# A graph network on Trainium2: the first weight of each stage moves behind the product with the adjacency matrix

## What was changed

Six things are changed together.

- The weights act on the products, (adj u) W1 and (adj x) W. Each chunk's sum is split into high and low, and W1 and W2 are both applied as three fp32r matmuls (`layer_1`, `layer_2`). W3 is applied in f32 with the chunk as the stationary side (`turning`), which leaves nodes on partitions; the bias b3, now along the free axis, is added by VectorE (`add_bias`) and ScalarE applies the activation twice, for the high part and for the whole.
- x is loaded with nodes on partitions and is split as loaded: no projection of x at the start, and no transposes, of `h` or of the last sums. gcn_W acts on the finished sums of the last product (`project`), so the last stage has four f32 matmuls per chunk where it had four transposes, and the adding of x and the layer norm follow on their output.
- The load and the split of x chunk c stand at visit 2c; before, chunk c+1 stood there.
- In each sweep the sums of three diagonal corners stay open in their PSUM banks (`OPENED`) until their band closes them, where before they were read into `part` and opened again. The last sweep's order is different too. Banks are given out by who is read first.
- `total` and `proj` have two buffers each; a wait for the whole chunk is in places a wait for its high part only.
- The stages stand further apart: W1 at +3 visits, W2 at +6, W3 at +8, ready at +10 (before: W2 +3, W3 +6, projection +8, ready +9), in the last product +4 for the projection (before: +2 for the transposes).

```diff
-LOWER_1, LAYER_2, LOWER_2, LAYER_3, PROJECT, P_LOWER = 1, 3, 4, 6, 8, 9
-ADD_X, TURN, ROOT, SCALE, NORMALIZE, NORM_P_LOWER = 7, 9, 10, 11, 12, 12
+SPLIT = ["uv_W1", "uv_W2", "vu_W1", "vu_W2"]
+FULL = ["uv_W3", "vu_W3", "gcn_W"]
+BIASES = ["uv_b1", "uv_b2", "vu_b1", "vu_b2"]
+SPREAD = ["uv_b3", "vu_b3"]
+
+
+LOWER_SUM, LAYER_1, LOWER_FIRST, LAYER_2, LAYER_3, ADD_BIAS, THIRD, P_LOWER = 1, 3, 4, 6, 8, 8, 9, 10
+MEASURE, ROOT, INVERT, NORMALIZE, NORM_P_LOWER = 10, 11, 12, 13, 14
+
+PROJECT, LAST_MEASURE, LAST_ROOT, LAST_INVERT, LAST_NORMALIZE = 4, 5, 6, 7, 8
 
 SPACING = [2] * NORMED + [4, 3]
 BETWEEN = 12
-LAST_TURN, LAST_MEASURE, LAST_ROOT, LAST_SCALE = 2, 2, 3, 4
...
-        for r in (1, 2, 3):
+            opened[r] = self.open(k, rows[r], goal)
+            self.one(rows[r], self.band([rows[r]]), opened[r])
+
+        for r in range(1, OPENED + 1):
+            corner(r, "finish")
+        corner(0, "finish")
+        self.one(rows[1], self.band(rows[:1]), opened[1])
+        for r in range(OPENED + 1, CHUNKS - 1):
             corner(r, "more")
-        corner(0, "finish")
-        self.one(rows[1], self.band(rows[:1]), self.open(k, rows[1], "finish"))
-        for r in (4, 5, 6):
-            corner(r, "more")
-        made = self.one(rows[2], self.band(rows[:2]), self.open(k, rows[2], "finish"))
+        made = self.one(rows[2], self.band(rows[:2]), opened[2])
         self.one(rows[1], self.band(rows[:1]), self.open(k + 1, rows[1], "keep"))
         second = self.open(k + 1, rows[2], "keep")
         for t in made:
             self.visit(t, second)
         for r in range(3, CHUNKS - 1):
-            first = self.open(k, rows[r], "finish")
+            first = opened[r] if r <= OPENED else self.open(k, rows[r], "finish")
...
+        opened = [self.open(LAST, rows[r], "finish") for r in range(1, OPENED + 1)]
+        for r in range(1, OPENED + 1):
+            self.one(rows[r], self.band(rows[1:r + 1]), opened[r - 1])
         self.one(rows[0], self.band(rows[:1]), self.open(LAST, rows[0], "finish"))
-        for r in range(1, CHUNKS - 1):
-            self.one(rows[r], self.band(rows[:r]), self.open(LAST, rows[r], "finish"))
+        for r in range(1, OPENED + 1):
+            self.one(rows[r], self.band(rows[:1]), opened[r - 1])
+            self.one(rows[OPENED + r], self.band(rows[:OPENED + r + 1]), self.open(LAST, rows[OPENED + r], "finish"))
...
+                s.read = max(s.read, self.chunks[-2].start + BETWEEN)
...
+            s.bank = min(range(BANKS), key=lambda b: -1 if holder[b] is None else self.sums[holder[b]].read)
...
-            load_x(0)
...
+            for t in range(len(tiles)):
+                if t % IN_BAND == 0 and t // IN_BAND < CHUNKS:
+                    load_x(t // IN_BAND)
                 load(t)
...
             def raise_x(c):
-                act.wait_ge(proj_done, c + 1)
-                nc.scalar.activation(p_high[0][:, blocks_of(c)], (proj, flip)[c % 2][:],
+                act.wait_ge(x_loaded[c], 16)
+                nc.scalar.activation(p_high[0][:, blocks_of(c)], resid[:, blocks_of(c)],
                                      ACT.Copy).then_inc(p_high_ready, 1)
...
+            def raise_sum(i):
+                wait_sum(i)
+                nc.scalar.activation(h_high[i % 2][:], summed(i)[:], ACT.Copy).then_inc(sum_raised, 1)
 
             def first_layer(i):
-                if i >= 2:
...
+                act.wait_ge(layer_1_done, i + 1)
+                if i >= 2 and plain(i - 2):
+                    act.wait_ge(p_low_ready, CHUNKS + i - 1)
+                bias = b[f"{way_of(i)}_b1"][:]
+                nc.scalar.activation(h_high[i % 2][:], layer[0][:], ACT.Prelu, bias=bias,
+                                     alpha=SLOPE).then_inc(first_raised, 1)
+                nc.scalar.activation(h[i % 2][:], layer[0][:], ACT.Prelu, bias=bias,
+                                     alpha=SLOPE).then_inc(first_ready, 1)
 
             def second_layer(i):
                 act.wait_ge(layer_2_done, i + 1)
-                rectify(layer[i % 2][:], b[f"{way_of(i)}_b2"][:], i).then_inc(second_ready, 1)
+                nc.scalar.activation(h[i % 2][:], layer[1][:], ACT.Prelu, bias=b[f"{way_of(i)}_b2"][:],
+                                     alpha=SLOPE).then_inc(second_ready, 1)
 
             def third_layer(i):
-                act.wait_ge(layer_3_done, i + 1)
...
+
+                act.wait_ge(biased, i + 1)
+                if plain(i):
+                    k, c = sum_of(i).product + 1, sum_of(i).chunk
+                    if k >= 2:
+                        act.wait_ge(visited, over_with(k - 2, c))
+                    nc.scalar.activation(p_high[k % 2][:, blocks_of(c)], h[i % 2][:], ACT.Prelu,
+                                         alpha=SLOPE).then_inc(p_high_ready, 1)
+                nc.scalar.activation(h[i % 2][:], h[i % 2][:], ACT.Prelu, alpha=SLOPE).then_inc(third_ready, 1)
...
+            def raise_normed(i):
+                c = sum_of(i).chunk
+                act.wait_ge(normed_ready, i - NORM + 1)
+                act.wait_ge(visited, over_with(LAST - 2, c))
+                nc.scalar.activation(p_high[LAST % 2][:, blocks_of(c)], resid[:, blocks_of(c)],
+                                     ACT.Copy).then_inc(p_high_ready, 1)
+
+            def take(i):
+                wait_sum(i)
+                act.wait_ge(proj_done, i - 1)
+                nc.scalar.activation(total[i % 2][:], acc[sum_of(i).bank][:], ACT.Copy).then_inc(taken, 1)
...
             for n in range(END):
-                if n % IN_BAND == 0 and n // IN_BAND + 1 < CHUNKS:
-                    raise_x(n // IN_BAND + 1)
-                if n == 2 * TILES // 3:
-                    split_weights()
+                if n % IN_BAND == 0 and n // IN_BAND < CHUNKS:
+                    raise_x(n // IN_BAND)
+                if n == TILES - 1:
+                    raise_weights()
                 for i, chunk in enumerate(chunks):
                     if layered(i):
                         if n == chunk.start:
+                            raise_sum(i)
+                        if n == chunk.start + LAYER_1:
                             first_layer(i)
                         if n == chunk.start + LAYER_2:
                             second_layer(i)
-                        if n == chunk.start + LAYER_3:
+                        if n == chunk.start + THIRD:
...
+            def lower_sum(i):
+                dve.wait_ge(sum_raised, i + 1)
+                nc.vector.tensor_tensor(h_low[i % 2][:], summed(i)[:], h_high[i % 2][:].bitcast(F32),
+                                        ALU.subtract).then_inc(sum_lowered, 1)
...
+            def add_bias(i):
+                dve.wait_ge(proj_done, i + 1)
+                nc.vector.tensor_tensor(
+                    h[i % 2][:].rearrange("p (j d) -> p j d", d=D), proj[i % 2][:].rearrange("p (j d) -> p j d", d=D),
+                    b_spread[f"{way_of(i)}_b3"][:].unsqueeze(1).to_broadcast([D, IN_CHUNK, D]),
+                    ALU.add).then_inc(biased, 1)
...
+            def measure(i):
+
+                if layered(i):
+                    dve.wait_ge(third_ready, i + 1)
+                    source = h[i % 2]
+                else:
+                    dve.wait_ge(proj_done, i + 1)
+                    source = proj[i % 2]
+                    dve.wait_ge(normed_ready, i - NORM)
+                    if i >= FINAL + 2:
+                        dve.wait_ge(out_stored[i % 2], 16 * ((i - FINAL) // 2))
+                nc.vector.tensor_tensor(h[i % 2][:], source[:], resid[:, blocks_of(sum_of(i).chunk)],
                                         ALU.add).then_inc(x_added, 1)
-
-            def measure(i, source):
+                dve.wait_ge(x_added, i - NORM + 1)
...
+            def with_high(target, name, i):
+                nc.tensor.matmul(target[:], w_low[name][:], h_high[i % 2][:], start=True, stop=False)
+                nc.tensor.matmul(target[:], w_high[name][:], h_high[i % 2][:], start=False, stop=False)
+
+            def with_low(target, name, i):
+                return nc.tensor.matmul(target[:], w_high[name][:], h_low[i % 2][:], start=False, stop=True)
+
+            def layer_1(i):
+                if i == 0:
+                    pe.wait_ge(w_low_ready, len(SPLIT))
+                pe.wait_ge(sum_raised, i + 1)
+                if i:
+                    pe.wait_ge(first_ready, i)
+                with_high(layer[0], f"{way_of(i)}_W1", i)
+                pe.wait_ge(sum_lowered, i + 1)
+                with_low(layer[0], f"{way_of(i)}_W1", i).then_inc(layer_1_done, 1)
+
+            def layer_2(i):
+                pe.wait_ge(first_raised, i + 1)
+                if i:
+                    pe.wait_ge(second_ready, i)
+                with_high(layer[1], f"{way_of(i)}_W2", i)
+                pe.wait_ge(first_lowered, i + 1)
+                with_low(layer[1], f"{way_of(i)}_W2", i).then_inc(layer_2_done, 1)
+
```

(111 more changed lines are left out.)

281 lines of the change are left out of this document (84 added, 197 removed).

## The program it belongs to

```python
def _mlp(x, W1, b1, W2, b2, W3, b3):
    a = leaky_relu                                  # slope 0.01
    x = a(x @ W1 + b1); x = a(x @ W2 + b2)
    return a(x @ W3 + b3)

u = x                                               # x: 4096 x 128, adj: 4096 x 4096, f32
for _ in range(3):
    v = _mlp(adj @ u, uv_W1, uv_b1, uv_W2, uv_b2, uv_W3, uv_b3)
    u = _mlp(adj @ v, vu_W1, vu_b1, vu_W2, vu_b2, vu_W3, vu_b3)
x = layernorm(x + v)                                # the last u is not used
x = layernorm(x + adj @ (x @ gcn_W))
```

## Baseline

| what | before |
|---|---|
| time, median of 3 runs | 1257.14 us (1254.93 to 1259.19) |
| the profiled execution: its time, and its span | 1257.98 us, 1256.2 us |
| TensorE (PE) busy | 1191.8 us, 95% |
| VectorE (DVE) busy | 744.6 us, 59% |
| ScalarE (ACT) busy | 690.8 us, 55% |
| granted TensorE clock, mean of the span | 0.982 |
| DMA | 265.63 MB, mean 211 GB/s |
| `total` of VectorE, 128x512 (L540) | 689 ns each |
| `h_high` of ScalarE from `total`, 128x512 (L404) | 724 ns each |
| `h_low` of VectorE, 128x512 (L545) | 688 ns each |
| `low`, the low part of a tile (L503) | 1221 ns each |

### Its profile

How to read it: one execution, slowest core, us unless ns; L and a number is a source line. 1 busy time by engine, 2 the same in 40 slices (tenths; PEclk the granted TensorE clock), 3 DMA queues, 4 the chain that set the end, 5 groups by cost and what they waited for, 6 DMA issues and landing times.

```text
span 1256.2 us, 14181 instructions
## 1 busy us (share of the span) xinstructions
PE 1191.8 (95%) x5298; PEld 970.8 (77%) x5298; DVE 744.6 (59%) x877; ACT 690.8 (55%) x867; POOL 10.8 (1%) x27
## 2 busy tenths in 40 slices
PE   6999999999899999899999999999989999996886
PEld 5888888887688888778888778888877888875665
DVE  5886545556645545844454765555475555667875
ACT  5776555455645444744444655454466554556664
POOL 2000000000000000000000000000000000000000
PEclk9999999999999999999999999999989999998998
DMA  9987665655555555754565655555573556567784
GB/s 328 307 310 265 235 225 204 235 201 200 187 175 176 183 186 199 264 179 145 175 210 201 235 179 174 188 193 169 206 261 105 184 168 218 183 205 273 265 302 162
DMA packets 73938, 265.63 MB, mean 211 GB/s; under 512 B 8496, under 2 KB 8624, under 8 KB 73872
## 3 DMA queue, kind: packets, MB, share of 16 engines
q1 hardware_dynamic: 73008, 262.77, 61.2%
q0 software_dynamic: 864, 1.97, 0.4%
HBM read 262.61 MB, written 2.10 MB: 211 GB/s over the span
## 4 chain that ended last, share of the span: by engine, by line
PE 70%; DVE 15%; ACT 8%; issue 4%; DMA 2%; ACTq 0%; SPq 0%; DVEq 0%
PE acc L732 61%; DVE low L503 10%; ACT high L380 5%; PE proj L648 3%; PE layer L664 2%; ACT h L405 2%; DMA raw<-adj_dram 2%; PE layer L666 1%; PE layer L665 1%; DVE h_low L550 1%; DVE h_low L545 1%; DVE total L540 1%; ACT h L452 1%; DVE part L529 1%; PE flip L692 0%
## 5 line engine op out<-in xcount | busy, mean ns | idle before, releaser
L503 DVE TENSOR_TENSOR low<-raw,high 128x1024 fp32r<-128x1024 f32 x496 | 592.0, 1221 | 317.0 <-ACT high L380 315.0
L732 PE MATMUL acc<-high,p_low 128*128 128x512 f32 x1536 | 610.4, 397 | 7.4 <-DVE low L503 2.9
L732 PE MATMUL acc<-low,p_high 128*128 128x512 f32 x1536 | 604.9, 394 | 0.0
L732 PE MATMUL acc<-high,p_high 128*128 128x512 f32 x1536 | 604.8, 394 | 0.0
L380 ACT ACTIVATE high<-raw 128x1024 fp32r<-128x1024 f32 x496 | 501.2, 1054 | 87.6 <-DMA raw<-adj_dram 73.1
L732 PEld LDWEIGHTS acc<-high,p_low 128*128 128x128 f32 x1536 | 293.2, 191 | 69.2 <-DVE low L503 5.5
L732 PEld LDWEIGHTS acc<-low,p_high 128*128 128x128 f32 x1536 | 292.2, 190 | 62.6
L732 PEld LDWEIGHTS acc<-high,p_high 128*128 128x128 f32 x1536 | 292.9, 191 | 60.7
L540 DVE TENSOR_TENSOR total<-acc,part 128x512 f32<-128x512 f32 x35 | 24.1, 689 | 89.0 <-PE acc L732 89.0
L404 ACT ACTIVATE h_high<-total,b_vu_b 128x512 fp32r<-128x512 f32 x14 | 10.1, 724 | 86.1 <-DVE total L540 86.1
L545 DVE TENSOR_TENSOR h_low<-h,h_high 128x512 fp32r<-128x512 f32 x40 | 27.5, 688 | 38.2 <-ACT h L405 38.2
(11 more groups left out here) (75 smaller groups left out, 457.7 us busy)
## 6 DMA issues: line engine op xcount, KB each, us to landing
raw<-adj_dram SPq DMA_DIRECT2D x496, 512.0 KB, 4.5
resid<-x_t_dram SPq DMA_DIRECT2D x8, 256.0 KB, 6.7
out_t_dram<-h POOLq DMA_DIRECT2D x6, 256.0 KB, 3.1
out_t_dram<-h SPq DMA_DIRECT2D x2, 256.0 KB, 3.2
w_vu_W<-vu_W_dram POOLq DMA_DIRECT2D x3, 64.0 KB, 5.9
w_uv_W<-uv_W_dram POOLq DMA_DIRECT2D x2, 64.0 KB, 5.3
w_uv_W<-uv_W_dram SPq DMA_DIRECT2D x1, 64.0 KB, 1.8
w_gcn_W<-gcn_W_dram POOLq DMA_DIRECT2D x1, 64.0 KB, 5.8
```

Of the source, the lines that this page charges most:

```text
L503: nc.vector.tensor_tensor(low[t % SLOTS][:], raw[t % RAWS][:], high[t % SLOTS][:].bitcast(F32), ALU.subtract).then_inc(low_ready, 1)
L732: done = nc.tensor.matmul(bank[:], p[parity][:, at:at + D], a[slot][:, columns], start=(n == s.opens and j == 0 and m == 0), stop=(n == s. ...
```

## Timing with the edit

Faster: a run takes 1.5% less time than it did.

The changed kernel takes 1238.08 us (median of 4 runs, 1237.48 to 1239.57) against 1257.66 us of the kernel before (4 runs): ratio 0.9848, 95% interval 0.9829 to 0.9868, 19.6 us faster. The spans of the two profiled executions are 1235.9 and 1256.2 us.

A forecast was written before the change was run, and what follows sets the result against it. The prediction took TensorE to bound the kernel, busy 194.57 of 200 us in the middle. Its terms, -15 -4 -8 +4 -9 +3 = -29 us, gave 1228 us, range 1206 to 1252.

The forecast's parts named there:

- Work stays, idle time goes: Whole kernel: almost all of TensorE's work is left, so the gain must come from its idle time and what follows.
- The middle, 15 us of waits and 4 us of transposes off: Middle: of 19.4 us of W2's waits on the first low part, 15 us go, and 4 us for transposes.
- The end, 8 us of waits off and 4 us of projections on: End: of 15.3 us of waits for the total, 8 us go; the f32 projections give 4 us back.
- The clock, 9 us: TensorE after waits: matmuls start 0.43 us apart instead of 0.223; with fewer waits 9 us come off.
- The start, 3 us on: Start: x chunk 1 is split behind tile 7, so DMA still paces the first row of tiles: 3 us on.
- The strongest rival: Start idles at low clock, about 15 us; ScalarE and VectorE lose their lead on tiles: about 1268 us, slower 0.11.

## Afterwards

### Why the prediction was right about the direction, and where its sum missed

**The cause of the outcome.** The kernel became 19.6 us faster (1257.7 to 1238.1 us) because TensorE stalls less for the small steps of a chunk in the plain sweeps and in the last one. From visit 16 to visit 568 that gave 21.5 us, in the last sweep 14.2 us. 16.4 us were lost again in 72 visits, mainly because the layer norm's last steps were moved two visits too far. With only these steps put back near (+9 to +12 instead of +10 to +14) the kernel took 1224.5 us. The forecast was 29 us, to 1228 us, and the gain was two thirds of it. By a mark of 2%, below which two kernels count as the same, a gain of 1.5% is too small to be called faster; the prediction gave that outcome 0.05 and faster 0.84.

**Work stays, idle time goes: right in the plain sweeps and the last one, not over the span.** The prediction said that TensorE's work would be nearly unchanged and that the gain would come from its idle time. A plain sweep has 881 instructions before and after, and took 202.2 and 196.7 us; idle time in it fell from 5.3 to 2.5 us, the busy time from 196.95 to 194.19 us. In the last sweep idle time fell from 20.9 to 10.8 us. But it rose from 10.9 to 19.3 us up to visit 16 and from 7.0 to 20.3 us in the layer norm stretch, so that over the span it is 64.4 us before and 65.4 us after.

**The middle, 15 us of waits and 4 us of transposes off: the waits right, the transposes not there.** Visits 16 to 568 gave 21.5 us: 10.1 us of idle time and 11.4 us of busy time, with the same number of instructions. None of the 64 transposes stands in these visits, all come later, so their 4 us are no part of the 21.5. The wait for a chunk's first low part was 14.4 us in the three plain sweeps; in the changed kernel that wait and the one for the chunk ahead are 6.5 us. In the kernel before, with only the stages set one visit further apart and a second buffer for `total`, these visits gave 12.6 us and the wait went to 10.7 us, so distance helps. The order of visits with three sums kept open is worth little: with the old order put back a plain sweep took 197.6 us instead of 196.8. How the 21.5 us split between distance, the first matmuls that start on the high part alone, and the rest of the changed chain was not tried and stays open.

**The step that failed: the layer norm stretch was given no cost.** The prediction spread its gain over all the sweeps and named no new wait for the middle. It missed that the visits of product 5 begin inside product 4's sweep. The first of them that reads a normed chunk is visit 588. That chunk starts at visit 576, so its low part stood at visit 588 before (+12) and stands at 590 now (+14), behind the visit that needs it. The timeline of the changed kernel there, start and us:

```profile
929.10 1.63 ACT L463 ACTIVATE resid<-h,shift,rstd 128x128 f32<-128x128 f32 x4
930.76 0.63 ACT L471 ACTIVATE p_high<-resid 128x512 fp32r<-128x512 f32 x1
931.42 0.69 DVE L614 TENSOR_TENSOR p_low<-resid,p_high 128x512 fp32r<-128x512 f32 x1 [0.37 <-ACT p_high L471]
932.26 0.77 PE L730 MATMUL acc<-high,p_low 128*128 128x512 f32 x1 [6.00 <-DVE p_low L614]
```

Normalization, high part and low part run one behind the other, and TensorE stands for 6.00 us until the last is done. There are three such waits, 15.1 us in all, at visits 588, 592 and 619. Visits 568 to 640 took 140.9 us instead of 124.5; with the distances put back 129.0, so the distance is 11.9 us of the 16.4. Most of the rest is a wait of 4.0 us before visit 580, which the new order of visits brings: it opens a sum in a bank whose corner closed only at visit 579 and is not yet read. With the old order put back that wait is gone, and the stretch took 137.2 us.

The chain is also longer than it was. Before, the high and low part were made from the scaled projection, beside the normalization and not behind it:

```profile
942.33 0.68 DVE L594 TENSOR_TENSOR scaled<-proj,rstd 128x512 f32<-128x512 f32 x1
943.04 0.64 ACT L442 ACTIVATE p_high<-scaled 128x512 fp32r<-128x512 f32 x1 [0.32 <-DVE scaled L594]
943.58 1.49 ACT L452 ACTIVATE resid<-flip,shift,rstd 128x128 f32<-128x128 f32 x4
943.71 0.69 DVE L601 TENSOR_TENSOR p_low<-scaled,p_high 128x512 fp32r<-128x512 f32 x1
```

At the same +12 the wait for the low part was 2.4 us before and is 5.6 us with the distances put back; that the longer chain makes this difference was not tried. With the distances put back the gain was 33.2 us, more than the 29 forecast. So the forecast came as near as it did because two errors had opposite signs: this stretch at nothing, and the end too small.

**The end, 8 us of waits off and 4 us of projections on, and a share of the clock: right in direction, too small.** The last sweep went from 132.1 to 117.9 us. The prediction put it down to the distance alone, +4 visits for +2. That alone doesn't do it: with the distance but with the old wait of each chunk for the normalization of the chunk ahead, the sweep took 128.4 us; without that wait but with the old distance it took 133.3 us. The prediction didn't speak of the wait for the chunk ahead, although it stood among the waits of before with 5.6 us. At +4 with that wait kept it is 13.3 us, in three waits, each at a chunk that starts three visits behind the one ahead: the normalization of the chunk ahead stands at its +8, which is visit +5 of this chunk, and the projection that waits for it at +4.

**The clock, 9 us: too large over the whole.** The granted clock of the last sweep was 0.92 before and 1.00 after; in the two kernels with one step taken back it was 0.93 and 0.94, and busy time 111.7 and 113.8 us instead of 107.1 us. Busy time is no measure of the clock alone: from visit 16 to 184 it fell from 250.20 to 246.30 us at a clock of 1.00 in both kernels. Nearer to it are the matmuls of 512 columns that start 0.40 to 0.46 us ahead of the next instead of some 0.23 us, inside a stretch of lower clock. From visit 16 on there were 64 of them before (20 in the plain sweeps, 12 in the layer norm stretch, 32 in the last sweep), and 35 after, all in the layer norm stretch. At 0.2 us each this is an estimate of 10 us gained in the plain sweeps and the last one, and of 5 us lost with the layer norm, so of 6 us from visit 16 on. In the first 30 us the clock was lower than before, 0.77 against 0.94. And a lower clock doesn't always lengthen a stretch: with the layer norm steps put back the last sweep ran at a clock of 0.97 with 109.1 us busy, and took 118.2 us, hardly more than at 1.00. The Trainium skill, "TensorE: Matmul & The Clock Gate", section "Wait — 56ns, not 53.3ns?", has matmuls of 512 columns start 426.7 ns apart at 1.2 GHz and 215.7 ns apart at 2.4 GHz. By that page, the trace agrees at the lower level, 0.43 us between starts behind the waits; at the upper level it shows some 0.226 us (1217.67, 1217.89, 1218.12, 1218.35 us in the kernel before), and the measurement decides.

**The start, 3 us on: the place right, the size smaller.** The prediction said that x's second chunk, now split behind tile 7, would keep the first row of tiles paced by DMA. TensorE began at 7.6 us instead of 12.8, then waited 11.2 us for that chunk's low part, and was at visit 16 0.9 us later than before. With x's chunks loaded and split one band earlier it was there at 42.3 us instead of 48.0, with DMA at 346 GB/s instead of 326, and the kernel took 1232.7 us instead of 1238.1. So the place of the split held the start back, and the DMA alone did not.

**The strongest rival, a slower kernel at 1268 us from a start at the low clock and lost leads:** the start did run at the low clock (0.77 in the first 30 us, 0.94 before), but by visit 16 the two kernels were level within 0.9 us, and from there to the last visit the changed kernel was ahead in every stretch but the one with the layer norm.

### What to carry to other kernels

When stages are moved apart to hide a chain, list for every product of the chain the first instruction that reads it, in all loops that run interleaved, and check the new place against the earliest reader, not the usual one; two visits too far in one stage cost 13.6 us here, 11.9 of them in its own stretch. When a wait in a chunked pipeline is removed, look at the next wait of the same instruction and at the distance together: with either alone the last sweep took 128.4 or 133.3 us against 132.1 before, with both 117.9. And compare two kernels of one plan by the index of the work, not by time: the total said -20 us, the stretches said -38 and +18.

### What was not expected of the hardware

- Waits cost more than their recorded length. In a plain sweep of the kernel before 2.7 us more idle time came with 2.8 us more busy time than in the changed kernel, for the same 881 instructions (5.3 and 196.95 us against 2.5 and 194.19); in the last sweep of the kernel with the one added wait 5.7 us more idle time came with 4.6 us more busy time (16.5 and 111.68 us against 10.8 and 107.09 us, 491 instructions each). Part of it is the lower clock behind the waits, part are stalls that the records count as busy; how much each is wasn't separated.
- Less waiting on TensorE went with more DMA throughput: the last sweep read at 301 GB/s in the changed kernel and at 266 to 277 GB/s where one of the two waits stood, with the same tiles to load. In the program a load waits until its tile is free, and that until TensorE's visits are done, so a TensorE that stands holds the loads back.
